# Softmax denominators summed across partition quarters by small SBUF transfers and VectorE

**Profiler page.** The page is one execution under the profiler, slowest core; times in us unless marked ns, Lnnn a source line. Parts: engine busy times, 40 slices in busy tenths (PEclk is TensorE's granted clock), DMA queues, the critical chain, the costliest instruction groups (busy, mean ns, idle before and its releaser), DMA issues.

```text
span 1865.9 us, 34668 instructions; the slowest of 8 cores (1845.1 to 1865.9 us)
## 1 busy us (share of the span) xinstructions
PE 1663.7 (89%) x12444; PEld 605.4 (32%) x12444; DVE 756.8 (41%) x972; ACT 1391.8 (75%) x1568; POOL 165.2 (9%) x207
## 2 busy tenths in 40 slices
PE   3777699993877988799999999999999999899998
PEld 2333345441222422222223422224322234222233
DVE  3427688744784758822112231122231123211223
ACT  2445487744886699998997699996799886799940
POOL 1111111120000000100100010010001100010001
PEclk9888899997999999999999999999999999899999
DMA  8944356188555555711200020020001100220037
GB/s 180 254 154 140 138 186 225 81 256 252 166 168 155 165 174 164 218 38 35 69 24 23 24 58 24 24 80 23 24 24 49 55 23 1 52 63 24 13 114 258
DMA packets 54506, 195.76 MB, mean 105 GB/s; under 512 B 6340, under 2 KB 12484, under 8 KB 52552
## 3 DMA queue, kind: packets, MB, share of 16 engines
q1 hardware_dynamic: 31384, 122.25, 20.8%
q0 software_dynamic: 22960, 71.31, 13.3%
HBM read 159.99 MB, written 41.94 MB: 108 GB/s over the span
## 4 chain that ended last, share of the span: by engine, by line
PE 68%; DMA 10%; ACT 8%; DVE 8%; issue 5%; SPq 0%; DVEq 0%; ACTq 0%; POOL 0%; POOLq 0%
PE pw L1235 14%; PE pw L1137 13%; PE pw L1219 12%; PE pw L1158 11%; ACT PTW L682 6%; DMA twb<-wupT 5%; PE pw L1167 4%; PE pw L1087 4%; PE pw L1075 3%; PE pw L1063 3%; DMA q_sc<-kst 2%; PE pt L1045 2%; PE pw L1184 1%; DMA yt<-y_sc 1%; DVE recs L936 1%
## 5 line engine op out<-in xcount | busy, mean ns | idle before, releaser
L682 ACT ACTIVATE PTW<-pw 128x1024 bf16<-128x1024 f32 x1024 | 1015.8, 1023 | 122.7 <-PE pw L1139 86.6
L1137 PE MATMUL pw<-attnT,ktg 64*128 64x512 bf16 x1024 | 398.5, 391 | 52.0 <-ACT PTW L682 50.5
L1139 PE MATMUL pw<-attnT,ktg 64*128 64x512 bf16 x1024 | 400.5, 393 | 0.0
L1158 PE MATMUL pw<-PTW,vg 128*32 128x512 bf16 x4096 | 321.8, 391 | 3.6 <-DVE rawb L924 2.1
L1235 PE MATMUL pw<-wdn,hT 128*128 128x512 fp8e4 x1024 | 283.6, 383 | 2.2 <-DVE recs L936 2.1
L1137 PEld LDWEIGHTS pw<-attnT,ktg 64*128 64x128 bf16 x1024 | 94.3, 93 | 476.0 <-issue 475.5
L1219 PE MATMUL pw<-xf,wup 128*128 128x512 bf16 x1024 | 224.0, 381 | 7.2 <-DVE recs L936 5.1
L1167 PE MATMUL pw<-PTW,ones_bf 128*32 128x512 bf16 x2048 | 202.8, 386 | 0.0
L924 DVE COPY rawb<-pw 128x512 f32<-128x512 f32 x32 | 22.1, 691 | 310.6 <-PE pw L1158 310.6
L1219 PEld LDWEIGHTS pw<-xf,wup 128*128 128x128 fp8e4 x1024 | 99.9, 98 | 130.4 <-issue 12.6
L688 ACT ACTIVATE hT<-pw 128x512 bf16<-128x512 f32 x128 | 76.1, 597 | 85.1 <-PE pw L1219 85.0
(11 more groups left out here) (97 smaller groups left out, 1379.7 us busy)
## 6 DMA issues: line engine op xcount, KB each, us to landing
twb<-wupT SPq DMA_DIRECT2D x64, 512.0 KB, 5.6
twb<-wdnT SPq DMA_DIRECT2D x64, 512.0 KB, 4.6
xbuf<-x_rot SPq DMA_DIRECT2D x14, 2048.0 KB, 11.4
kt_sc<-kst POOLq DMA_DIRECT2D x16, 512.0 KB, 8.9
vp_sc<-vst POOLq DMA_DIRECT2D x16, 512.0 KB, 5.1
twb<-x_rot SPq DMA_DIRECT2D x16, 512.0 KB, 3.5
y_sc<-twb POOLq DMA_DIRECT2D x16, 512.0 KB, 2.9
yt<-y_sc SPq DMA_DIRECT2D x16, 512.0 KB, 6.1
```

The source lines that it names most:

```text
L682: s.activation(PTW[n % NPT][:, :], pW[n % 2][:, :], AF.Exp, bias=0.0, scale=SCALE).then_inc(a_e, 1)
L1137: t.matmul(pW[n % 2][:, 0:QTS], ktg[0:64, kc * 128:(kc + 1) * 128], attnT[0:64, col:col + QTS], start=True, stop=True)
L1139: t.matmul(pW[n % 2][:, 512:512 + QTS], ktg[64:128, kc * 128:(kc + 1) * 128], attnT[64:128, col:col + QTS], start=True, stop=True).then_in ...
L1158: ins = t.matmul(pNum[quad * 32:quad * 32 + 32, 0:QTS], vg[:, kc * 128 + quad * 32:kc * 128 + quad * 32 + 32], PTW[n % NPT][:, hd * 512:hd ...
```

**Old kernel.**

| | before |
|---|---|
| time, median of 3 runs | 1870.56 us (1866.38 to 2010.73) |
| time of the profiled execution | 1868.04 us |
| its span, slowest core | 1865.9 us |
| TensorE busy | 1663.7 us (89%) |
| ScalarE busy | 1391.8 us (75%) |
| VectorE busy | 756.8 us (41%) |
| GpSimd busy | 165.2 us (9%) |
| span by core | 1845.1 to 1865.9 us |
| mean granted clock by core | 0.958 to 0.963 |

**Reference program.**

```python
def attention(x):                      # 16 heads of 64
    q = x @ q_w.T + q_b
    xd = depthwise_conv(x, conv_w, stride=2) + conv_b      # 4096 keys
    k, v = xd @ k_w.T + k_b, xd @ v_w.T + v_b
    att = softmax((q @ k.T) / sqrt(64))                    # per head
    return (att @ v) @ out_w.T + out_b

def ternary_linear(x, w):
    alpha = mean(abs(w))
    w_t = sign(w) * (abs(w) > 0.5 * alpha)
    rms = sqrt(sum(x * x)) / sqrt(d)
    return (x / (rms + 1e-8)) @ w_t.T

def ffn(x):
    return ternary_linear(gelu(ternary_linear(x, w_up)), w_down)
```

**Patch.** The matmul with `half_f` that added the two quarters of each head (`spread`) is removed. VectorE still copies `pDen` to `denb`. GpSimd's queue then issues four transfers, each of 32 partitions x 512 f32 (64 KB), that write the neighbouring quarter of `denb` into `recs`; VectorE adds `recs` to `denb` and takes the reciprocal of that. The normalisation of a block (`block_out`) moves from the second pair of the next block to the sixth (`XC`).

```diff
@@ -38,6 +38,7 @@
 NBLK = G * NQT
 NPAIR = NBLK * KVG // 2
 CPB = KVG // 2
+XC = 6
 
 def w_tile(w, width, it):
 
@@ -155,7 +156,6 @@
     cb_sb = sb("cb_sb", [128, G], F32)
     cw_sb = sb("cw_sb", [128, 3 * G], F32)
     ones_bf = sb("ones_bf", [128, 32], BF16)
-    half_f = sb("half_f", [128, 128], F32)
     ones_sq = sb("ones_sq", [128, 128], F32)
     thr_t = [sb(f"thr{i}", [128, 1], F32) for i in range(2)]
     nthr_t = [sb(f"nthr{i}", [128, 1], F32) for i in range(2)]
@@ -244,8 +244,9 @@
 
     d_q, d_kc, d_vc = sems("d_q", 2), sems("d_kc", 4), sems("d_vc", 4)
     d_k7, d_v7 = sem("d_k7"), sem("d_v7")
-    p_qk, a_e, p_av, p_den, p_sum = (sem(n) for n in ("p_qk", "a_e", "p_av", "p_den", "p_sum"))
-    v_raw, v_den, v_rcp, v_num, v_att = (sem(n) for n in ("v_raw", "v_den", "v_rcp", "v_num", "v_att"))
+    p_qk, a_e, p_av, p_den = (sem(n) for n in ("p_qk", "a_e", "p_av", "p_den"))
+    v_raw, v_den, d_den, v_dsum, v_rcp, v_num, v_att = (
+        sem(n) for n in ("v_raw", "v_den", "d_den", "v_dsum", "v_rcp", "v_num", "v_att"))
 
     d_tl, v_cmp, v_tern = sems("d_tl", NTWB), sem("v_cmp"), sem("v_tern")
     v_dg, p_b1, v_b1, v_xf, d_xf = sem("v_dg"), sem("p_b1"), sem("v_b1"), sem("v_xf"), sem("d_xf")
@@ -513,9 +514,19 @@
             e.wait_ge(v_y, 2 * t + 2)
             e.dma_start(out=y_sc[t * 128:(t + 1) * 128, :], in_=xo[t % 2][:, :]).then_inc(d_yp[t % 2], 16)
 
+        def exchange(blk):
+            e.wait_ge(v_den, blk + 1)
+            if blk >= 1:
+                e.wait_ge(v_num, blk)
+            for q in range(4):
+                lo, fr = 32 * q, 32 * (q ^ 1)
+                e.dma_start(out=recs[lo:lo + 32, :], in_=denb[fr:fr + 32, :]).then_inc(d_den, 16)
+
         for c in range(NPAIR + 2):
             blk, r = divmod(c, CPB)
             g, qt = divmod(blk, NQT)
+            if c % CPB == 1 and c > CPB:
+                exchange(c // CPB - 1)
             if qt == NQT - 1 and r in (6, 10, 14) and g + 1 < G:
                 j = (r - 6) // 4
                 e.wait_ge(p_qk, KVG * blk + 8 * (j + 1))
@@ -716,9 +727,6 @@
 
     def dve_program(v):
         v.memset(ones_bf[:, :], 1.0)
-        for lo, hi in ((0, 64), (64, 128)):
-            v.memset(half_f[lo:hi, lo:hi], 1.0 / 32.0)
-            v.memset(half_f[lo:hi, 64 - lo:128 - lo], 0.0)
         v.memset(ones_bsq[:, :], 1.0)
         v.memset(ones_sq[:, :], 1.0)
         v.memset(tiny[:, :], 1e-30)
@@ -923,17 +931,17 @@
                 v.wait_ge(v_att, blk)
             v.tensor_copy(rawb[:, :], pNum[:, 0:QTS]).then_inc(v_raw, 1)
             v.wait_ge(p_den, CPB * (blk + 1))
-            if blk >= 1:
-                v.wait_ge(p_sum, blk)
             v.tensor_copy(denb[:, :], pDen[:, 0:QTS]).then_inc(v_den, 1)
 
         def block_out(blk):
             g, qt = divmod(blk, NQT)
             col = g * NQ + qt * QTS
-            v.wait_ge(p_sum, blk + 1)
+            v.wait_ge(d_den, 64 * (blk + 1))
+            v.tensor_tensor(denb[:, :], denb[:, :], recs[:, :], ALU.add).then_inc(v_dsum, 1)
             if blk == 0:
                 wait_all(v, kv_stored)
-            v.reciprocal(recs[:, :], aux_bank(CPB * (blk + 1) + 1)[:, 0:QTS]).then_inc(v_rcp, 1)
+            v.wait_ge(v_dsum, blk + 1)
+            v.reciprocal(recs[:, :], denb[:, :]).then_inc(v_rcp, 1)
             v.wait_ge(v_rcp, blk + 1)
             v.wait_ge(v_raw, blk + 1)
             v.tensor_tensor(rawb[:, :], rawb[:, :], recs[:, :], ALU.mult).then_inc(v_num, 1)
@@ -994,12 +1002,12 @@
                                    xo[t % 2][:, half * 512:half * 512 + 512],
                                    ALU.mult, ALU.add).then_inc(v_y, 1)
 
-        for c in range(NPAIR + 3):
-            if c % CPB == 0 and c > 0:
+        for c in range(NPAIR + XC + 1):
+            if c % CPB == 0 and CPB * NBLK >= c > 0:
                 block_sums(c // CPB - 1)
             for i in dn_groups(c - 1):
                 down_out(i)
-            if c % CPB == 2 and c > CPB:
+            if c % CPB == XC and c > CPB:
                 block_out(c // CPB - 1)
             for u in range(NOWN):
                 if c == R1C[u]:
@@ -1178,12 +1186,6 @@
             if aux_read[0] is not None:
                 t.wait_ge(*aux_read[0])
 
-        def spread(blk, c, q):
-            t.wait_ge(v_den, blk + 1)
-            take_bank(q)
-            t.matmul(aux_bank(c)[:, 0:QTS], half_f[:, :], denb[:, :], start=True, stop=True).then_inc(p_sum, 1)
-            aux_read[0] = (v_rcp, blk + 1)
-
         def spread_r1(u, c, q):
             t.wait_ge(v_dg, u + 1)
             take_bank(q)
@@ -1265,8 +1267,6 @@
             scores(2 * c + 3)
             for k in range(dn_slots(c - 1), dn_slots(c)):
                 down(k)
-            if c % CPB == 1 and c > CPB:
-                spread(c // CPB - 1, c, groups_begun(c))
             for u in range(NOWN):
                 if c == R1C[u] + 1:
                     spread_r1(u, c, groups_begun(c))
@@ -1278,7 +1278,6 @@
             for wi in range(2):
                 if c == THR[wi] - 2:
                     threshold(wi, groups_begun(c))
-        spread(NBLK - 1, NPAIR + 1, 40 * NOWN)
         for i in range(2 * NOWN * QSUB):
             out_rows(i)
 
```

**Outcome.** The kernel now needs 1.6% less time.

| | before | changed |
|---|---|---|
| time, median | 1868.47 us (4 runs) | 1838.4 us (4 runs) |
| ratio, 95% interval | | 0.9839 [0.9819, 0.9859] |
| time of the profiled execution | 1868.04 us | 1835.22 us |
| its span, slowest core | 1865.9 us (core 0) | 1833.6 us (core 2) |
| TensorE busy | 1663.7 us | 1631.4 us |

The changed kernel is 1.6% faster, about 30 us. One of the four runs of each kernel (2010.73 and 2053.65 us) lies 140 us or more over the others and is left out of the ratio, as runs far above the others of their kernel are in the experiments too. The granted clock is the same, so the time didn't come from there.

A forecast was written before the change was run, and what follows sets the result against it. The prediction took TensorE to set the pace where the change acts (ScalarE ahead only earlier, 650 to 830 us), and summed 1870.6 - 20 - 4 - 2.5 = 1844 us, with a range of 1832 to 1862 us.

The forecast's parts named there:

- 23 matmuls at 0.86 us in the stretch that TensorE bounds, 20 us: Blocks whose down groups run beside attention, from pair 144 of 512: TensorE sheds 23 f32 matmuls of 0.86 us, 20 us.
- two passes: The f32 matmul taken off TensorE, one per block, 32 in all, counted as two passes.
- 4 us for the first eight blocks, as half the matmul's length each: Early blocks, where ScalarE or loads set the pace: half of each removed matmul's length gained, 4 us.
- 2 to 3 us for gaps ahead of the matmul: Gaps ahead of the matmul, like 1.63 us before the last, lay on the chain a few times: 2 to 3 us gained.
- Nothing gained or lost at the end: After the last block: exchange, addition and reciprocal come 3 us later, less 2.7 us of vanished gap and matmul: no gain.
- the exchange's issues ahead of the last partial store: At the end, on GpSimd: the exchange's 0.53 us issues stand ahead of the last partial store.
- The exchange has slack inside the stage: Inside the stage, transfers, addition and later normalisation have slack: VectorE idles, sums not needed for another ten pairs.
- The rival of the prediction: GpSimd issues late, VectorE stalls before down evictions: 2 us in each of 23 blocks, over 1890 us; slower by over 2%: 0.06.

**Why the prediction was right in its main term, and where its terms were off.**

The main cause of the measured 30 us: TensorE is the limit for most of the attention stage, and it no longer runs the f32 matmul that added the two quarters of each head. With that matmul put back on TensorE, for all blocks but the last, with nobody reading its result and everything else of the change kept, the kernel took 1863.75 us, as long as the kernel before on the same chip (1863.56 us, ratio 0.999 [0.997, 1.0011]; the changed kernel's is 0.9839), and the blocks took 27.2 us longer than in the changed kernel, 0.88 us on average for each of 31 matmuls. That run has the exchange and the later normalisation too, so neither of them is the source of the gain by itself.

- *23 matmuls at 0.86 us in the stretch that TensorE bounds, 20 us.* Right. The pitch of a block, from one copy of the denominators to the next, went from 34.98 to 34.13 us, 23 x 0.85 = 19.6 us. The prediction called the matmul two passes, after the two instructions that the profile shows. A pass with bf16 columns (fp8 weights) over 512 columns takes 0.217 us in the chain of the first `up` burst (51.96 us for 240, at the same granted clock of 1.00 as the late blocks), so the f32 matmul costs as much as four of them. The Trainium skill, page "FP8 and Floating Point Precision", section "TensorE Precision Notes", states four passes through the array for true FP32; by that rule, the trace agrees.
- *4 us for the first eight blocks, as half the matmul's length each.* The size was off, and so was the place. Those blocks gained 7.4 us (321.8 to 314.4), of which 6.7 us lie in the single block with the first `up` burst, and the other seven together 0.7 us. With the matmul kept and unread that block gained nearly as much (100.9 to 94.6 us), so its gain isn't the matmul's length.
- *2 to 3 us for gaps ahead of the matmul.* Right for the gaps ahead of it: in two late blocks the matmul waited for VectorE to evict a `down` result from its bank, and each of them took 1.2 us more than the usual pitch with the matmul (36.2 us) and nothing more without it (34.13 us), 2.5 us in all. But the prediction left out the gaps behind the matmul, on the same banks. The matmul's result shared two banks with `up` and `down`, and the next of these waited until VectorE's 3.36 us reciprocal had read it. In the chain of the kernel before, an `up` matmul starts at 584.10 us right after a reciprocal that VectorE reached late. With the bank freed by a copy ahead of the reciprocal and nothing else changed, the kernel before came to 0.998 [0.9962, 0.9999] of its time, its first-burst block went from 100.9 to between 95 and 96 us and the block after the last burst from 37.0 to 35.0 us. With the matmul kept and unread, the blocks were 6.5 us shorter than before. So the term left out is about 4 to 6 us, most of it in the early block above.
- *Nothing gained or lost at the end.* Wrong: the stretch from the last denominator copy to the end grew from 67.1 to 71.9 us. The prediction set 3 us of delay against 2.7 us of gap and matmul saved. The delay was about right: the first output addition came 11.8 us after the copy instead of 8.1 us. But the saving on TensorE is worth nothing there: TensorE fills four banks and then waits for VectorE's first eviction, 6.20 us in the changed kernel. The prediction also had the exchange's issues ahead of the last partial store; they came behind it. With the last block alone summed by the matmul the first addition came after 8.4 us, but the stretch still took 69.7 us, and the ratio (0.9831) can't be told from the changed kernel's. So some 2 us of the loss go with the exchange in that trace, and the cause of the rest stays open.
- *The exchange has slack inside the stage.* True only because the normalisation had moved from the second pair of a block to the sixth as well, which the prediction mentioned without pricing. With it back at the second pair and the exchange kept, the kernel took 1863.54 us: the early blocks outside the first burst lost 21 us (from 220.2 to 241.1 us), because VectorE stood still 26.7 us between 470 and 760 us for seven exchanges, ahead of its work on the weight tiles. The rival of the prediction, VectorE standing still for the exchange, was thus a real mechanism, though by way of weight tiles in the early blocks and not of `down` evictions in the late ones. The late blocks kept their gain (972.9 us beside 970.6).

The sum: -2.1 us at the start, -33.7 us in the blocks, +4.8 us at the end, -31.0 us in the median of the cores, beside 30 us measured and 26.5 us predicted. Two errors, the wait behind the matmul left out and the end too kind, partly cancelled, which is luck. The predicted 1844 us also started from 1870.6 us, the median of three runs; a fourth brought it to 1868.47 us, and 2.1 of the 5.6 us between 1844 and the measured 1838.4 us are that.

No run has the later normalisation alone, with the matmul still in use, so what the move would do by itself isn't shown.

Why a transfer is needed at all: the Trainium skill, page "VectorE: DVE Perf Modes", section "Why `tensor_reduce` can't reduce along partition axis", says that each partition lane of VectorE is a pipeline of its own with no path across lanes. No run here shows that.

**What to carry to other kernels.**

A small f32 matmul on an engine that is the limit costs its own time at every call (0.85 us here), and on top of it the time for which it waits for its bank and for which the next user of that bank waits for whoever reads it; read all three off the chain, before and behind the matmul. When a quick engine's work is handed to a transfer and VectorE, the transfer's latency has to be hidden by moving the consumer later in VectorE's order, above all where VectorE feeds other work: here the swap without the move was worth nothing (1863.54 us, with 1863.56 us for the kernel before on the same chip), and with it 30 us. At the end of this kernel there was nothing to hide it behind (the first output addition came 3.7 us later), so the last call is to be priced by itself.

**What the runs showed of the hardware that was not expected.**

The exchange's transfers, 64 KB between partitions of SBUF, took longer to land where more else was moving: 1.9 us in the median (at most 3.6) between 830 and 1700 us, where the core moved 44 GB/s in the mean, and 3.0 us (at most 5.0) between 470 and 760 us, where it moved 182 GB/s. The other cores show the same, 1.9 us late and 2.6 to 3.7 us early. The Trainium skill, page "DMA: Bandwidth & Descriptors", section "Anatomy of one DMA — SWDGE (gpsimd) path", gives a fixed cost of about 2.0 us and a part that grows with the bytes; the trace agrees in the late stage, and is above it beside the weight loads.

The 3.36 us reciprocal of 128 x 512 f32 takes the same from SBUF (3353 ns) as from PSUM (3356 ns), nearly five times an addition or copy of that shape (0.69 us).
